# Graph layer and mixture of experts on one core: clears moved to ScalarE, bf16 degree sums, an earlier start on the y tiles

## The chip, the cores and the metric

The kernel runs on one core of a Trainium2 chip. The metric is the device time of one execution in microseconds.

## What is computed

For 1250 nodes with 1024 features and 40000 weighted edges, in float32:

```
xn  = layernorm(x)
w_out, w_in     = segment_sum(edge_weight, src), segment_sum(edge_weight, dst)
deg_out, deg_in = edge counts by src and by dst, at least 1
c   = edge_weight * rsqrt(w_out[src] * w_in[dst])
agg = segment_sum((xn * rsqrt(deg_out)[:, None])[src] * c[:, None], dst) * rsqrt(deg_in)[:, None]
x1  = x + relu(agg @ W + b) + linear_attention(xn @ W_qkv + b_qkv)
out = x1 + top-2 mixture of 8 experts(layernorm(x1))
```

The kernel turns the graph part round: it makes y = xn @ W first, gathers the edges into a dense matrix of weights between nodes (`adj`), and multiplies that with y. The factors that depend on the source node scale y, those of the target node scale the result.

## The kernel before, in words

Nodes are in 10 tiles (NT) of 125 (TT). Matrix products run as three fp32r products of a high and a low part each (`three`, L1218), so every operand is split: ScalarE writes the high part, VectorE the low part.

The stages in order are: layernorm and transposes; a placing of the edges; projections and linear attention in two halves; the y stage; aggregation with the residual, the second layernorm and the router's logits; the ranking of tokens; the experts.

**Edges.** VectorE makes a record of four floats per edge (`rec`: source and target within their tiles, both plus 1, and the weight split in two, L771 to L780) and a place for it, sorted by the pair of tiles (100 pairs). GpSimd writes the records to memory with 320 indirect DMAs (L682) while the projections run, and loads them back as `rl` in 416 chunks of 128 edges of one pair each (L688). Four chunks make a group, 104 groups (NGR).

**The y stage** has 20 row tiles (n): 10 node tiles for each half of the 1024 columns of y. A row tile is 8 slots of three matmuls (`row_tile`, L1266). From n = 2 on, the groups are laid among the slots by a fixed rule, `groups_at` (L386): group k goes to slot k * 144 // 104 of the 144 that are left, so that of thirteen groups eight stand in the slot next to the one before and five have a plain slot between. For each group k, with two sets of buffers and two pairs of PSUM banks in turn:

- VectorE makes the one-hots of the targets and of the sources, `ohd` and `ohs` (`one_hots`, L976), two groups ahead, then adds the sums of group k from PSUM to a window of `adj` (L997) whose place it reads from a table.
- ScalarE (`weighted`, L533) and GpSimd (L692) multiply `ohd` by the weights `wt` for two chunks each, giving `mvt`.
- TensorE (`chunk_group`, L1350) clears the two banks with two matmuls that write zeros (L1356), as soon as the sums of group k - 2 have been added; adds four degree columns per chunk, `ohd` against the records (L1361); and adds the weights themselves, `ohs` against `mvt` (L1369). The column in PSUM where a chunk's sums go is loaded into registers for four groups at a time (L1375).

ScalarE copies each finished row tile to `ty` (L554), from which SP stores it to memory (`in_two`, L380: two DMAs). At n = 9 the second half of W is split slot by slot, by ScalarE (L484) and VectorE (L816).

**Between the y stage and aggregation.** When the last group is added, VectorE sums degrees out of `adj` and makes the factors `nsc` (L1003 to L1027), ScalarE taking the square root. When the last store has landed, SP loads the y tiles into four buffers `yraw`, and ScalarE and VectorE split each into `y_hi` and `y_lo` with the source factor as scale (L572, L1031). The blocks of `adj` for a target tile are split without scale, in two halves of five blocks (`adj_hi`, `adj_hi_dve`, `adj_lo`).

**Aggregation** (`aggregate`, L1397): for each target tile, ten source tiles of six matmuls; at each source tile TensorE waits for its `y_lo`. It begins when the last row tile has been copied (`g_evac`). Behind it VectorE scales by the target's factor and goes on (`residual`, L1041).

The queue of SP works in its written order: stores of row tiles, the bias `bgb`, the wait for all stores, then the loads of y.

Of the kernel before, what the change touches and what calls it, by code (L numbers as in the profile page):

```python
# [5 lines left out]
F32 = mybir.dt.float32  # L6
# [35 lines left out]
RB = 4  # L42
MAGIC = 1.5 * 2.0**23
# [47 lines left out]
def build(nc, x, edges_c, w_c, wmain, bqkv, bg, wr_t, wpre, wgate, wpost, out, debug=None):  # L91
    with ExitStack() as ctx:
# [88 lines left out]
        rec = at(take(EC * 16), [TT, EC, 4], FR, "rec")  # L181
# [17 lines left out]
        rl = at(CST, [128, NCH, 4], FR, "rl")  # L199
        ohd = at(CST + 6656, [128, 2, CG, TT + 1], FR, "ohd")  # L200
        ohs = at(CST + 10688, [128, 2, CG, TT], F32, "ohs")
        mvt = at(CST + 14688, [128, 2, CG, 128], F32, "mvt")
        wt = at(CST + 18784, [128, NCH], F32, "wt")
# [4 lines left out]
        y_hi = at(A, [TT, NT, D], FR, "y_hi")  # L208
        y_lo = at(A + 40960, [TT, NT, D], FR, "y_lo")
        yraw = at(RAW, [TT, 4, D], F32, "yraw")  # L210
# [31 lines left out]
        wrt = at(o, [128, HC, NX], F32, "wrt")  # L242
# [11 lines left out]
        minus = at(EBO + 512, [128, NCH], FR, "minus")  # L254
# [5 lines left out]
        rec_d = dram("rec_d", [128 * NCH, 4], FR)  # L260
# [52 lines left out]
        wt_ok = sem("wt_ok")  # L313
# [7 lines left out]
        y_in = [sem(f"y_in{i}") for i in range(4)]  # L321
# [62 lines left out]
        SPOTS = 8 * (2 * NT - GT0)  # L384

        def groups_at(n, s):  # L386

            at_ = 8 * (n - GT0) + s
            return [k for k in range(NGR) if n >= GT0 and k * SPOTS // NGR == at_]

# [4 lines left out]
        def _(sp):  # L395
# [25 lines left out]
            for g in range(2):  # L421
                with sp.Fori(0, NT // 2) as it:
                    for c in range(2):
                        sp.wait_ge(g_evac, it * 2 + (g * NT + c + 1))
                        in_two(sp, y_v[:, it * 2 + c, g, :], ty[:, :], y_st[c])

            sp.wait_ge(g_evac, 2 * NT)
            sp.dma_start(bgb[:, :], bg.partition_broadcast(TT)).then_inc(bg_in, 16)
            for c in range(2):
                sp.wait_ge(y_st[c], 32 * NT)  # L430
                sp.wait_ge(sa_st[c], 64)
            for j in range(NT):
                if j >= 4:
                    sp.wait_ge(yl_ok, j - 3)
                in_two(sp, yraw[:, j % 4, :], yt_v[:, j, :], y_in[j % 4])
# [39 lines left out]
        def _(act):  # L475
# [57 lines left out]
            def weighted(k):  # L533

                act.wait_ge(ohd_ok, k + 1)
                for c in range(CG // 2):
                    act.activation(mvt[:, k % 2, c, 0:TT + 1], ohd[:, k % 2, c, :].bitcast(F32), ACT.Copy,  # L537
                                   scale=wt[:, k * CG + c:k * CG + c + 1]).then_inc(mva_ok, 1)
# [1008 lines left out]
```

## Time and profile before

| | us |
|---|---|
| median of three runs (1683.57 to 1688.08) | 1686.37 |
| the profiled execution | 1688.36 |
| its span, first to last instruction | 1686.2 |
| TensorE busy in it | 1459.1 |
| VectorE busy | 938.0 |
| GpSimd busy | 670.1 |
| ScalarE busy | 383.9 |

The mean granted TensorE clock is 0.933 of full speed. PE is TensorE's matmuls, PEld its weight loads, PEldq what its queue does itself; DVE is VectorE, ACT ScalarE, POOL GpSimd, SP the engine that only issues DMAs here. A share in square brackets behind a row is the engine's idle time before it, with what ended it. Matmul durations include the time through the array, so successive ones overlap; what one costs is read from the distance of the starts.

### The profile page before, as it was taken

What the parts mean: (1) busy time and instruction counts of PE and PEld (TensorE: products, weight loads), DVE (VectorE), ACT (ScalarE), POOL (GpSimd) and SP (SyncE); (2) the same over time, 40 slices, a digit from 0 to 9 for tenths busy, and PEclk for the clock granted to TensorE, in tenths of its full rate; (3) what the DMA queues carried; (4) which work ended last, traced back from release to release, by engine and by line L of the source; (5) the groups of instructions that cost most, each with busy time, mean ns of one, the idle gap of its engine ahead of it and who ended that gap; (6) DMA issues with size and microseconds to landing.
All of it is one profiled execution on the core that took longest, in us unless ns stands there. A gap on an engine that the chain in (4) does not pass through costs nothing.

```text
span 1686.2 us, 22781 instructions
## 1 busy us (share of the span) xinstructions
PE 1459.1 (87%) x7788; PEld 1218.8 (72%) x7788; DVE 938.0 (56%) x1866; ACT 383.9 (23%) x769; POOL 670.1 (40%) x579
## 2 busy tenths in 40 slices
PE   2489989879988699999996999770999999999996
PEld 2367878767878577777774787640978988988984
DVE  7956556556453566776666554484164265356341
ACT  2112011212021122332223000112143243334220
POOL 1688778888787033333331111025021230231210
PEclk9999999989999799999998999755899999999998
DMA  4343233333233300000007343306265575584541
GB/s 143 63 65 52 3 52 34 45 53 52 3 52 33 113 13 14 20 19 14 19 13 189 122 126 117 123 1 202 65 214 142 152 232 146 148 245 138 160 126 33
DMA packets 194285, 149.96 MB, mean 89 GB/s; under 512 B 143290, under 2 KB 154178, under 8 KB 194209
## 3 DMA queue, kind: packets, MB, share of 16 engines
q1 hardware_dynamic: 45400, 108.64, 20.7%
q0 software_dynamic: 146800, 38.82, 14.6%
q10 hardware_dynamic: 2009, 1.51, 0.3%
q8 instruction: 46, 0.75, 0.2%
q14 instruction: 30, 0.25, 0.1%
HBM read 116.24 MB, written 34.91 MB: 90 GB/s over the span
## 4 chain that ended last, share of the span: by engine, by line
PE 76%; DVE 12%; DMA 5%; issue 4%; ACT 1%; POOL 1%; ACTq 0%; SPq 0%; POOLq 0%; DVEq 0%; PEldq 0%
PE P L1220 19%; PE P L1221 19%; PE P L1222 19%; PE P L1369 6%; PE P L1361 3%; PE P L1356 2%; PE P L1463 1%; PE P L1422 1%; DMA bq<-bqkv 1%; DMA yraw<-y_d 1%; PE P L1285 1%; DVE s_lo L816 1%; DVE hits L1140 1%; PE P L1299 1%; DMA attn_d<-sa 1%
## 5 line engine op out<-in xcount | busy, mean ns | idle before, releaser
L682 POOL DMA_INDIRECT rec_d<-rec,place_e x320 | 401.4, 1254 | 138.5 <-issue 138.5
L1220 PE MATMUL P<-s_hi,xt_hi 128*125 128x512 f32 x480 | 205.5, 428 | 3.9 <-DVE s_lo L816 3.9
L1221 PE MATMUL P<-s_lo,xt_hi 128*125 128x512 f32 x480 | 193.4, 403 | 0.0
L692 POOL TENSOR_TENSOR mvt<-ohd,wt 128x252 f32<-128x252 f32 x104 | 101.3, 974 | 230.4 <-DVE ohd L979 230.4
L1222 PE MATMUL P<-s_hi,xt_lo 128*125 128x512 f32 x480 | 192.8, 402 | 0.0
L1220 PE MATMUL P<-ex_hi,s_hi 128*128 128x392 f32 x512 | 176.6, 345 | 5.1 <-PE P L1222 5.1
L1221 PE MATMUL P<-ex_lo,s_hi 128*128 128x392 f32 x512 | 175.2, 342 | 0.0
L1222 PE MATMUL P<-ex_hi,s_lo 128*128 128x392 f32 x512 | 174.5, 341 | 0.0
L750 POOL DMA_INDIRECT out<-arow,places_tok x32 | 41.3, 1290 | 334.8 <-DVE arow L1191 308.4
L1180 DVE TENSOR_TENSOR gf<-sg,P 128x392 f32<-128x392 f32 x32 | 18.0, 563 | 205.8 <-ACT sg L622 205.8
L604 ACT CAST s_hi<-raw 128x512 fp32r<-128x512 f32 x192 | 107.3, 621 | 78.5 <-DMA raw<-wgate 47.3
L1175 DVE TENSOR_TENSOR s_lo<-raw,s_hi 128x512 fp32r<-128x512 f32 x192 | 121.9, 688 | 3.9 <-ACT s_hi L604 3.7
L979 DVE TENSOR_TENSOR ohd<-iota,rl 128x500 fp32r<-128x500 f32 x104 | 71.0, 683 | 91.9 <-PE P L1369 91.6
L537 ACT ACTIVATE mvt<-ohd,wt 128x126 f32<-128x126 f32 x208 | 71.9, 393 | 201.5 <-DVE ohd L979 201.5
L1369 PE MATMUL P<-mvt,ohs 128*125 128x128 f32 x832 | 117.2, 284 | 0.0
L1222 PEld LDWEIGHTS P<-s_hi,xt_lo 128*125 128x125 f32 x480 | 91.7, 191 | 23.5
L1220 PEld LDWEIGHTS P<-s_hi,xt_hi 128*125 128x125 f32 x480 | 92.5, 193 | 21.3 <-DVE xt_lo L838 4.2
L1221 PEld LDWEIGHTS P<-s_lo,xt_hi 128*125 128x125 f32 x480 | 92.3, 192 | 17.0
L1220 PE MATMUL P<-s_hi,g_hi 128*98 128x512 f32 x256 | 103.7, 405 | 0.3 <-PE P L1222 0.3
L1220 PEld LDWEIGHTS P<-ex_hi,s_hi 128*128 128x128 f32 x512 | 96.7, 189 | 8.3 <-issue 8.3
L1221 PE MATMUL P<-s_lo,g_hi 128*98 128x512 f32 x256 | 100.6, 393 | 0.0
L1222 PE MATMUL P<-s_hi,g_lo 128*98 128x512 f32 x256 | 100.4, 392 | 0.0
(242 smaller groups left out, 2826.2 us busy)
## 6 DMA issues: line engine op xcount, KB each, us to landing
raw<-wmain SPq DMA_DIRECT2D x32, 512.0 KB, 5.7
raw<-wpre SPq DMA_DIRECT2D x32, 512.0 KB, 5.4
raw<-wgate SPq DMA_DIRECT2D x32, 512.0 KB, 4.3
raw<-wpost SPq DMA_DIRECT2D x32, 512.0 KB, 4.7
rec_d<-rec,place_e POOLq DMA_INDIRECT x320, 2.6
attn_d<-sa SPq DMA_DIRECT2D x8, 625.0 KB
xin<-x SPq DMA_DIRECT2D x10, 448.0 KB
y_d<-ty SPq DMA_DIRECT2D x20, 224.0 KB
```

Of the source, the lines that this page charges most:

```text
L537: act.activation(mvt[:, k % 2, c, 0:TT + 1], ohd[:, k % 2, c, :].bitcast(F32), ACT.Copy, scale=wt[:, k * CG + c:k * CG + c + 1]).then_inc( ...
L604: act.copy(dst[:, s, :], raw[:, s, :]).then_inc(hi_ok, 1)
L682: pool.indirect_dma_start(out=rec_d, out_offset=bass.IndirectOffsetOnAxis(ap=place_e[:, k:k + 1], axis=0), in_=rec[:, k, :], in_offset=Non ...
L692: nc.gpsimd.tensor_tensor(mvt[:, k % 2, 2:CG, 0:TT + 1], ohd[:, k % 2, 2:CG, :].bitcast(F32), wt[:, k * CG + 2:(k + 1) * CG, None].broadca ...
L750: pool.indirect_dma_start(out=out, out_offset=place(e, a, 1), in_=arow[a][:, :], in_offset=None, bounds_check=T - 1, oob_is_err=False).the ...
L979: v.tensor_tensor(oh[:, k % 2, :, 0:TT], iota[:, None, :].broadcast_to([128, CG, TT]), rl[:, k * CG:(k + 1) * CG, a:a + 1].bitcast(F32).br ...
L1175: v.tensor_tensor(lo[:, q, :], raw[:, q, :], hi[:, q, :].bitcast(F32), ALU.subtract).then_inc(lo_ok, 1)
L1220: mm(out, lh, rh, start=first, stop=False)
L1221: mm(out, lh, rl_, start=False, stop=False)
L1222: return mm(out, ll, rh, start=False, stop=last)
L1361: mm(flat[0:TT, low + TT + 3:][:, bass.ds(spot[c], 4)], ohd[:, p, c, 0:TT], rl[:, k * CG + c, :], start=False, stop=True, skip_group_check ...
L1369: ins = mm(flat[0:TT, low:][:, bass.ds(spot[c], 128)], ohs[:, p, c, :], mvt[:, p, c, :], start=False, stop=True, skip_group_check=True)
```

## The change

- The clearing matmuls remain for groups 0 and 1 alone. From then on ScalarE clears a pair of banks with a copy from a block of zeros (`cleared`) when its sums have been added, and TensorE waits for that (`zero_ok`).
- The records are eight bf16 numbers: the fp32 weight as it is in two of them, the weight in three bf16 parts, target, source, 0. GpSimd makes the weight parts. `ohd` is bf16 with 128 columns, so that the degree sums are bf16 matmuls of 128 weight columns. The weights are read as fp32 from the records, and the pass that made `wt` is left out.
- VectorE's order for a group is: one-hot of targets, addition, one-hot of sources.
- The groups are laid into 136 slots, so that the last row tile (n = 19) has none.
- The source factor goes on `adj` instead of y: ten scaled blocks per target tile, high parts by ScalarE for all tiles, low parts by VectorE.
- The y tiles are taken in the order 1, 0, 2, 3, ..., through three buffers. The first three are loaded behind the store of n = 13; tile 1 is split at n = 15 and 16, tile 0 at n = 18, into places of their own. ScalarE makes the factors' square roots and scales the ten blocks of the first target tile before it copies row tile 19.

```
-        SPOTS = 8 * (2 * NT - GT0)
+        SPOTS = 8 * (2 * NT - 1 - GT0)
...
+            for i in range(NT):
+                n = NT + i
+                sp.wait_ge(g_evac, n + 1)
+                in_two(sp, y_v[:, i, 1, :], ty[:, :], y_st[n % 2])
+                if i == 3:
+                    sp.wait_ge(lo_ok, 8 * NG)
+                    sp.wait_ge(y_st[0], 32 * (NT // 2 + 2))
+                    sp.wait_ge(y_st[1], 32 * (NT // 2 + 1))
+                    for q in range(YB):
+                        y_load(q)
             sp.dma_start(bgb[:, :], bg.partition_broadcast(TT)).then_inc(bg_in, 16)
             for c in range(2):
                 sp.wait_ge(y_st[c], 32 * NT)
+            for q in range(YB, NT):
+                sp.wait_ge(yl_ok, q - YB + 1)
+                y_load(q)
...
+            def cleared(k):
+
+                act.wait_ge(adj_sum, k + 3)
+                act.copy(P[:, 4 + 2 * (k % 2):6 + 2 * (k % 2), 0:2 * BW],
+                         blank_w[:, None, :].broadcast_to([128, 2, 2 * BW])).then_inc(zero_ok, 1)
+
+            def y_high(q):
+
+                act.wait_ge(y_in[q % YB], 32 * (q // YB + 1))
+                act.copy(y_part(0, YSEQ[q]), yraw[q % YB][:, :]).then_inc(yh_ok, 1)
+
+            def adj_hi(i, j):
+
+                act.activation(w_hi[:, j, :], adj[:, bass.ds(i * (NT * BW) + j * BW, TT)], ACT.Copy,
+                               scale=nsc[:, 0, j:j + 1]).then_inc(wh_ok, 1)
...
                         if k + 1 < NGR:
                             weighted(k + 1)
+                        if 1 <= k < NGR - 1:
+                            cleared(k - 1)
...
                 act.copy(ty[:, :], P[0:TT, n % 4, :]).then_inc(g_evac, 1)
+                if n == EARLY:
+                    y_high(0)
+                if n == 2 * NT - 2:
+                    act.wait_ge(ch_mm, NGR)
+                    y_high(1)
+                    act.activation(rstd[:, 0:1], ones[0:TT, 0:1], ACT.Sqrt).then_inc(act_step, 1)
+                    act.wait_ge(nrm_ok, 1)
+                    act.activation(nrm[:, :, :], nrm[:, :, :], ACT.Sqrt).then_inc(nrm_sq, 1)
+                    act.wait_ge(nsc_ok, 1)
+                    for j in range(NT):
+                        adj_hi(0, j)
...
+            act.wait_ge(w_used, 8 * NG)
+            for q in range(2, NT):
+                y_high(q)
...
+            pool.wait_ge(edges_in, 64)
+            nc.gpsimd.tensor_copy(rec_b[:, :, 0:2].bitcast(F32), wc[:, :, None])
+            nc.gpsimd.memset(rec_b[:, :, 7:8], 0.0)
+            steps.then(nc.gpsimd.tensor_copy(rec_b[:, :, 2], wc[:, :]))
+            steps.then(nc.gpsimd.tensor_tensor(wc[:, :], wc[:, :], rec_b[:, :, 2], ALU.subtract))
+            steps.then(nc.gpsimd.tensor_copy(rec_b[:, :, 3], wc[:, :]))
+            nc.gpsimd.tensor_tensor(rec_b[:, :, 4], wc[:, :], rec_b[:, :, 3], ALU.subtract).then_inc(rec_w, 1)
...
                         if k + 2 < NGR:
-                            one_hots(k + 2)
+                            one_hot(k + 2, 5, ohd, ohd_ok)
                         blocks = adj[:, bass.ds(first[k % RB], CG * BW)].rearrange("p (b c) -> p b c", b=2)
                         dve.wait_ge(adj_sum, k + 2)
                         v.tensor_tensor(blocks, blocks, P[0:TT, 4 + 2 * (k % 2):6 + 2 * (k % 2), 0:2 * BW], ALU.add).then_inc(adj_sum, 1)
+                        if k + 2 < NGR:
+                            one_hot(k + 2, 6, ohs, ohs_ok)
...
+                if n == EARLY + 1:
+                    y_low(0)
...
+            def adj_lo(i):
+
+                for j in range(NT):
+                    dve.wait_ge(wh_ok, i * NT + (j + 1))
+                    v.scalar_tensor_tensor(out=w_lo[:, j, :], in0=adj[:, bass.ds(i * (NT * BW) + j * BW, TT)],
+                                           scalar=nsc[:, 0, j:j + 1], in1=w_hi[:, j, :].bitcast(F32),
+                                           op0=ALU.mult, op1=ALU.subtract).then_inc(wl_ok, 1)
...
-                pe.wait_ge(adj_sum, k + 1)
-                for b in range(2):
-                    mm(P[0:TT, 4 + 2 * p + b, 0:2 * BW], lower[0:1, 0:TT].bitcast(BF16)[:, 0:TT],
+                if k < 2:
+                    pe.wait_ge(adj_sum, 2)
+                    for b in range(2):
+                        mm(P[:, 4 + 2 * p + b, 0:2 * BW], lower[0:1, 0:TT].bitcast(BF16)[:, 0:128],
...
+                else:
+                    pe.wait_ge(zero_ok, k - 1)
                 pe.wait_ge(ohd_ok, k + 1)
                 for c in range(CG):
-                    mm(flat[0:TT, low + TT + 3:][:, bass.ds(spot[c], 4)], ohd[:, p, c, 0:TT], rl[:, k * CG + c, :],
+                    mm(flat[:, low + TT + 3:][:, bass.ds(spot[c], 4)], ohd[:, p, c, :], rl_b[:, k * CG + c, 2:6],
                        start=False, stop=True, skip_group_check=True)
```

## Rows read from the trace of the kernel before

**Rows 1.** The page's chain that ended last, shares of the span by engine.

```profile
PE 76%; DVE 12%; DMA 5%; issue 4%; ACT 1%; POOL 1%; ACTq 0%; SPq 0%; POOLq 0%; DVEq 0%; PEldq 0%
```

**Rows 2.** Busy time by stage: start:end length, busy per engine (x instructions), PEclk, DMA share, GB/s.

```profile
589.20:886.20 297.00, 296.04 (x1885) 228.64 (x1885) 201.80 (x321) 84.54 (x233) 101.30 (x104) 0.99 0.05 16
886.20:899.80 13.60, 0.05 (x1) 0.00 (x0) 5.64 (x19) 5.17 (x8) 0.00 (x0) 0.70 0.70 191
899.80:920.00 20.20, 17.59 (x60) 12.49 (x60) 13.06 (x12) 9.77 (x9) 0.12 (x1) 0.87 0.96 244
```

**Rows 3.** Order of time around one group: start us, us, engine, line, operation.

```profile
658.57 0.47 PE L1220 MATMUL P<-s_hi,xt_hi 128*125 128x512 f32 x1
...
659.34 0.40 PE L1220 MATMUL P<-s_hi,xt_hi 128*125 128x512 f32 x1
...
659.81 0.40 PE L1222 MATMUL P<-s_hi,xt_lo 128*125 128x512 f32 x1
...
660.14 0.19 PEld L1356 LDWEIGHTS P<-ones,lower 1*125 1x125 bf16 x2 [0.37 <-issue]
...
660.50 0.51 PEld L1361 LDWEIGHTS P<-rl,ohd 128*125 128x125 f32 x4 [0.18 <-issue]
...
660.93 0.95 PEld L1369 LDWEIGHTS P<-mvt,ohs 128*125 128x125 f32 x8
...
661.83 0.48 PE L1220 MATMUL P<-s_hi,xt_hi 128*125 128x512 f32 x1
...
662.12 0.68 DVE L979 TENSOR_TENSOR ohd<-iota,rl 128x500 fp32r<-128x500 f32 x1 [1.38 <-PE P L1369]
...
662.71 0.67 DVE L979 TENSOR_TENSOR ohs<-iota,rl 128x500 f32<-128x500 f32 x1
...
663.30 0.70 DVE L997 TENSOR_TENSOR adj<-adj,P 125x528 f32 x1
```

**Rows 4.** Groups of instructions by line and shape: busy us, mean ns, idle before.

```profile
L537 ACT ACTIVATE mvt<-ohd,wt 128x126 f32<-128x126 f32 x208 | 71.9, 393 | 201.5 <-DVE ohd L979 201.5
...
L816 DVE TENSOR_TENSOR s_lo<-raw,s_hi 128x512 fp32r<-128x512 f32 x64 | 41.1, 690 | 5.7 <-ACT s_hi L484 5.5
...
L484 ACT CAST s_hi<-raw 128x512 fp32r<-128x512 f32 x64 | 36.8, 618 | 133.0 <-PE P L1222 122.3 <-DMA raw<-wmain 9.3 <-PEq L1319 0.3
```

**Rows 5.** Order of time on TensorE where bf16 pairs follow fp32r matmuls.

```profile
200.91 0.73 PE L1245 MATMUL P<-bkt_oh,tri 125*125 125x100 bf16 x10
201.48 0.42 PE L1247 MATMUL P<-upto,last 125*125 125x100 f32 x2
```

**Rows 6.** TensorE's queue, by line: address loads of the stage; address computations of one group.

```profile
L1375 PEldq TENSOR_LOAD <-poff x26: 1101/1103/1294, 574.5 to 873.0; - x26
...
L1361 PEldq FUSED_REGOPS  x4: 46/46/46, 660.8 to 661.2; - x4
```

**Rows 7.** Order of time between the last y tile and the aggregation.

```profile
886.29 0.59 ACT L554 COPY ty<-P 125x512 f32<-125x512 f32 x1 [5.12 <-PE P L1222]
...
889.49 20.21 SPq L382 DMA_DIRECT2D yraw<-y_d  x20
...
890.88 0.28 DVE L1027 RECIPROCAL nsc<-nsc 125x20 f32<-125x20 f32 x1
...
897.29 1.15 ACT L572 ACTIVATE y_hi<-yraw,nsc 125x1024 fp32r<-125x1024 f32 x1 [7.55 <-DMA yraw<-y_d]
...
916.95 1.28 DVE L1031 SCALAR_TENSOR_TENSOR y_lo<-yraw,nsc,y_hi 125x1024 fp32r<-125x1024 f32 x1 [0.79 <-ACT y_hi L572]
```

**Rows 8.** Order of time, operations that leave VectorE, and GpSimd's first product.

```profile
19.39 0.46 DVE L778 CAST rec<-wc 125x320 fp32r<-125x320 f32 x1
19.88 0.74 DVE L779 TENSOR_TENSOR rec<-wc,rec 125x320 fp32r<-125x320 f32 x1
...
589.18 0.89 DVE L974 TENSOR_TENSOR wt<-rl 128x416 f32<-128x416 f32 x1
...
590.82 0.90 POOL L692 TENSOR_TENSOR mvt<-ohd,wt 128x252 f32<-128x252 f32 x1 [41.08 <-DVE ohd L979]
```

More of the change, by code:

```diff
@@ L42 @@
 RB = 4
+YSEQ = [1, 0] + list(range(2, NT))
+YB = 3
+EARLY = 15
 MAGIC = 1.5 * 2.0**23
@@ L180, in build @@
         CST = o
-        rec = at(take(EC * 16), [TT, EC, 4], FR, "rec")
+        rec_b = at(take(EC * 16), [TT, EC, 8], BF16, "rec_b")
         place_e = at(take(EC * 4), [TT, EC], I32, "place_e")
@@ L206, in build @@
         assert NCH * 16 <= 6656 and CST + 24864 <= EBO + 4096
-        y_hi = at(A, [TT, NT, D], FR, "y_hi")
-        y_lo = at(A + 40960, [TT, NT, D], FR, "y_lo")
-        yraw = at(RAW, [TT, 4, D], F32, "yraw")
+        y_hi = at(A, [TT, NT - 2, D], FR, "y_hi")
+        y_lo = at(A + 32768, [TT, NT - 2, D], FR, "y_lo")
+        y0 = at(CST + 10080, [TT, 2, D], FR, "y0")
+        y1 = at(RAW + 8192, [TT, 2, D], FR, "y1")
+        yraw = [at(off, [TT, D], F32, f"yraw{b}") for b, off in enumerate((RAW, RAW + 4096, CST + 18272))]
         w_hi = at(CST, [TT, NT, TT], FR, "w_hi")
@@ L320, in build @@
         nsc_ok = sem("nsc_ok")
-        y_in = [sem(f"y_in{i}") for i in range(4)]
+        y_in = [sem(f"y_in{i}") for i in range(YB)]
         yh_ok = sem("yh_ok")
@@ L389, in groups_at, with y_part @@
             return [k for k in range(NGR) if n >= GT0 and k * SPOTS // NGR == at_]
+        def y_part(part, j):
+            if j < 2:
+                return (y0, y1)[j][:, part, :]
+            return (y_hi, y_lo)[part][:, j - 2, :]
         block = ctx.enter_context(nc.Block())
@@ L420, in _, with y_load @@
             load_group(7)
[L421 to L427, printed above, removed]
+            def y_load(q):
+                in_two(sp, yraw[q % YB][:, :], yt_v[:, YSEQ[q], :], y_in[q % YB])
+            with sp.Fori(0, NT // 2) as it:
+                for c in range(2):
+                    sp.wait_ge(g_evac, it * 2 + (c + 1))
+                    in_two(sp, y_v[:, it * 2 + c, 0, :], ty[:, :], y_st[c])
+            for i in range(NT):
[8 more added lines that the diff above has]
+                        y_load(q)
             sp.dma_start(bgb[:, :], bg.partition_broadcast(TT)).then_inc(bg_in, 16)
@@ L430, in _ @@
                 sp.wait_ge(y_st[c], 32 * NT)
+            for q in range(YB, NT):
+                sp.wait_ge(yl_ok, q - YB + 1)
+                y_load(q)
+            for c in range(2):
                 sp.wait_ge(sa_st[c], 64)
[L432 to L435, printed above, removed]
             for c in range(2):
@@ L583, in _ @@
             root(0)
-            with act.Fori(0, NT - 1) as i:
+            with act.Fori(0, NT - 2) as i:
+                for h in range(2):
+                    adj_hi_half(i + 2, h, i * 2 + (h + 3))
                 h2_out(i)
                 root(i + 1)
+            h2_out(NT - 2)
+            root(NT - 1)
             h2_out(NT - 1)
@@ L1053, in _ @@
                 for c in range(2):
[L1054 to L1056 removed]
+                    adj_lo(it * 2 + (c + 1))
                     residual(it * 2 + c, c, it * 2 + (c + 1), st)
[L1058 to L1060 removed]
+            adj_lo(NT - 1)
             for c in range(2):
```

127 lines of the change are left out of this document (51 added, 76 removed).

## Prediction

> **What bounds the kernel now.** I read the chain of waits first: three quarters of it is TensorE [rows 1], so the question is what TensorE does and where it stands still. The busy time by stage answers it. In the 297.0 us in which 18 of the 20 y tiles run with the 104 edge groups between them, TensorE is busy 296.0 us; in the 13.6 us behind the last y tile it does nothing; in the next 20.2 us, the first aggregation, it is busy 17.6 us [rows 2]. The change lies in these three stretches.
>
> The order of time shows what a group costs [rows 3]. A slot is three matmuls of 512 columns; slots start at 658.57 and 659.34, and with a group behind the second the next starts at 661.83. Two slots and one group are 3.26 us; within a slot first and third matmul start 0.47 apart (659.34, 659.81), so a plain slot is three of some 0.23, 0.69, and a group 3.26 - 1.38 = 1.88. Check: 144 slots of 0.69 and 104 groups (26 address loads [rows 6] of four each) of 1.88 are 294.9 us, against 297.0 measured. Inside the group: the pair that clears the sum's banks begins at 660.14, its array 0.10 idle after the slot (659.34 + 0.69 = 660.03); the four degree pairs begin at 660.50, the four weight products at 660.93, the next slot at 661.83. So 0.10 + 0.36 for clearing, 0.43 for degrees, 0.90 for products, and 0.08 with which the next slot starts late.
>
> VectorE is no bound there: two one-hots and the addition start 0.59 apart at 662.12, 662.71 and 663.30, some 1.9 us per group ending with 0.70, and it waited 1.38 us before [rows 3].
>
> **Part 1, clears by ScalarE.** 102 of 104 clearing pairs leave TensorE: 0.36 each. The 0.10 of idle ahead stands only at the narrow clearing matmul; where bf16 pairs with full rows follow fp32r matmuls, their ten start at once [rows 5]. I take it as gone; if it stays, 10 us are lost. Gain 102 x 0.46 = 46.9.
>
> The price is a wait. ScalarE gets a copy of 528 elements per group. No row shows it writing PSUM; the nearest are its 512-element conversion at 618 ns [rows 4], which gives 0.64 at 528, and its 1024-element one at 1.15 [rows 7], the ends being 0.6 and 1.15. I take 0.64. Queued behind the clear on ScalarE are the next group's two weight products (393 ns each [rows 4]) and every eighth slot the y copy; together about 1.4 us per group, under the 1.9 that a group and its slot take. TensorE waits for the clear two groups on. That loop is: end of products to VectorE's start 0.29 (661.83 to 662.12), one-hot 0.60, addition 0.70 (which the change moves ahead of the second one-hot), clear 0.64, four degree pairs leaving the queue in about 0.44 [rows 6], products 0.90: 3.57 us for two groups, plus four handovers. The array needs 2 x 1.91 = 3.82 where groups stand in adjacent slots (below). It is close, not over.
>
> **Part 2, bf16 sums.** The degree pairs become bf16, with 128 weight columns. Ten bf16 pairs with 125 weight columns take 0.57 us (200.91 to 201.48 [rows 5]), 0.057 each, against 0.43 / 4 = 0.108. Gain 104 x 0.20 = 20.8. The Trainium skill, page "TensorE: Matmul & The Clock Gate", section "LDWEIGHTS (loading the stationary operand)", prices a weight load by its columns at 1.2 GHz whatever the type; by that a pair would stay at some 0.107 and this term would be nothing. The bf16 rows disagree with it, and the sum goes by the rows.
>
> A group is then 0.23 + 0.90 + 0.08 = 1.21, with its slot 1.90. TensorE's queue now counts: each fourth group it loads addresses for 1.10 us, 26 times, and the four address computations are about 0.13 apart [rows 6], while the clear releases the queue later than the addition did. Two such sets and the load are some 2.1 us of queue against 1.9 of array. I charge 0.35 per load, 9 us; the ends are none and the whole 1.10, 0 to 29.
>
> In tile 9 VectorE also makes eight low parts (690 ns each [rows 4]): 1.8 + 0.69 per slot with a group, 0.6 over the array, six groups: 3 us lost. The early y tile puts one 1.15 us conversion on ScalarE and one of about 1.28 on VectorE (both as in [rows 7]) among the groups: 1.5 us lost. GpSimd's product (0.90 [rows 8]) keeps its shape and is needed more than 1 us later: nothing, and if it slowed by more than that, the loop above would lengthen by the rest.
>
> **Part 3, records and weights.** Two conversions leave VectorE's opening chain, 0.46 + 0.74 [rows 8]: 1.2 us gained, as VectorE is what the chain runs through there. Their six successors go to GpSimd ahead of the scatters; GpSimd stands idle 41.08 us before its first product [rows 8], which covers them. The weight sum (0.89 [rows 8]) goes from before the first one-hot, two small memsets come: 0.6 gained.
>
> **Part 4, the tail.** Packing the groups into 136 slots instead of 144 costs TensorE nothing; it ends them 5.5 us before the last y tile does. Now: the y copy at 886.29, degree factors at 890.88 + 0.28, loads issued from 889.49, first y part at 897.29, last low part at 916.95 [rows 7]. After: the factors come about 0.8 us ahead of the tile's end; but ScalarE then scales ten blocks (0.35 each by the 126-element row, 393 ns [rows 4] less overlap) before it copies the last y tile, so that copy ends 3.3 us behind the tile instead of 0.7. All stores must land before the remaining seven tiles are read: issue at 3.3 + 2.6 = 5.9, first part at + 7.8 = 13.7. Ten tiles came 2.05 us apart through four buffers; through three I take 2.4: 6 x 2.4 = 14.4, then 2.5 for both parts and 1.7 for the last six matmuls: 32.3 against 33.8 us now (886.2 to 920.0 [rows 2]). Gain 1.5, between 6 gained and 3 lost. The scalings of the later tiles (3.5 us each on ScalarE, on VectorE the like in place of conversions) lie beside 60 matmuls of 0.23, 13.8 us: nothing.
>
> **Sum.** 46.9 + 20.8 - 9 - 3 - 1.5 + 1.2 + 0.6 + 1.5 = 57.5 us off the profiled 1688.36: 1630.9. That execution stands 2.0 above the median shown, so I predict 1629. Its own range is 1618 to 1642.
>
> **Rivals.** (a) The array alone is the limit: the queue's 9 us are hidden and the degree pairs come cheaper still, at half of 0.057, 104 x 0.11 = 11 more: 1609. For: the slots without a group let the queue get ahead. Against: the 1.10 us loads. The Trainium skill, same page, section "Weight-path perf modes — Fast Weight Load (FWL) and DoubleRow", says that weights of 128 columns in a type other than fp32 load about twice as fast; no row here has 128 bf16 columns, so it can't be checked.
> (b) Only the clearing matmuls' own time is gained: lead idle kept (10) and pairs not faster (20.8), with 4 of the 9 us of queue cost hidden by the longer array time: 57.5 - 10 - 21 + 4 = 30, 1656. For: the 0.18 idle before the degree pairs [rows 3] may belong to their wait and not to the array. A clear of 1.15 instead of 0.64 comes to the same: 0.51 / 2 per group, 104 times, 27 us.
> (c) Slower: the clear paces the groups. Every microsecond by which it is longer stretches the two-group loop by as much, 0.5 us per group, 52 in all. From 0.64 + 57.5 / 52 = 1.75 us the gain is gone; at 2.3 the kernel is at 1686 + 29 = 1715. Against: no ScalarE row of half a thousand elements is near it.
> (d) Nothing gained: the time goes over into the tail or to VectorE, whose 1.9 us per group is only a little below the array's; it would have to grow by half.
>
> **How the numbers follow.** Forecast 0.62, (a) 0.12, (b) 0.19, (c) 0.04, (d) 0.03. The range takes in (a)'s 1609 and (b)'s 1656: 1608 to 1657. A measurement of this kernel tells about 0.3%, 5 us, from no change. Faster is the forecast, (a) and (b), 0.93; same (d), 0.03; slower (c), 0.04.
>
> **What would show it.** Right: four clearing matmuls left; ScalarE's clear near 0.64; degree pairs 0.06 apart or less with no idle ahead; adjacent slots with a group about 2.0 apart; some 240 us for the grouped stage, tile 9 the longest. In the tail: y copy about 3 us behind the tile's end, parts 2.4 apart, first aggregation ended some 32 us behind. Wrong: TensorE waiting for the clear at most groups, with slots over 2.2 apart, or idle ahead of the degree pairs as before.

## The result and the profile after

The changed kernel takes 1635.87 us, the median of four executions (1635.66 to 1639.37), against 1687.22 for the kernel before on the same chip: ratio 0.9703, interval 0.9681 to 0.9725. The forecast of 1629 us was 0.4% low; faster was right, and the time lies in the forecast's own range of 1618 to 1642. The terms behind it did not hold as well as their sum.

The page's chain that ended last, by engine, answers to [rows 1]: TensorE's share fell from 76 to 72%, VectorE's rose from 12 to 15%.

```profile
PE 72%; DVE 15%; DMA 5%; issue 4%; ACT 2%; POOL 1%; ACTq 0%; SPq 0%; DVEq 0%; POOLq 0%; PEldq 0%
```

The busy time by stage (columns as in [rows 2]): the y tiles with groups, the gap behind the last tile, the first aggregation.

```profile
592.00:833.00 241.00, 233.33 (x1681) 183.90 (x1681) 205.98 (x346) 143.06 (x345) 64.07 (x104) 0.99 0.09 26
833.00:835.10 2.10, 0.17 (x2) 0.02 (x1) 1.94 (x7) 2.10 (x8) 0.00 (x0) 1.00 0.00 0
835.10:867.10 32.00, 19.69 (x60) 13.83 (x60) 11.03 (x13) 9.66 (x13) 1.12 (x1) 0.73 0.76 200
```

297 us became 241, near the 240 forecast. TensorE is no longer busy throughout (233 of 241), and VectorE is busy 206 of 241 where it was 202 of 297: the place has a second engine close to its limit. The idle 13.6 us behind the last tile went into the aggregation, which now starts 2.1 us behind the tile and then waits for parts of y.

The order of time around two groups answers to [rows 3]: start us, us, engine, line, operation.

```profile
612.83 0.55 PE L1419 MATMUL P<-rl_b,ohd 128*128 128x4 bf16 x4 [0.18 <-DVE ohd L1035]
613.43 1.13 PE L1427 MATMUL P<-mvt,ohs 128*125 128x128 f32 x8
614.32 0.47 PE L1275 MATMUL P<-s_hi,xt_hi 128*125 128x512 f32 x1
614.87 0.39 PE L1277 MATMUL P<-s_hi,xt_lo 128*125 128x512 f32 x1
615.10 0.25 PE L1419 MATMUL P<-rl_b,ohd 128*128 128x4 bf16 x4
615.20 0.70 DVE L1059 TENSOR_TENSOR adj<-adj,P 125x528 f32 x1
615.21 1.12 PE L1427 MATMUL P<-mvt,ohs 128*125 128x128 f32 x8
615.82 0.70 DVE L1035 TENSOR_TENSOR ohs<-iota,rl_b 128x500 f32<-128x500 f32 x1
615.93 0.60 ACT L566 CAST P<-blank_w 128x528 f32<-128x528 bf16 x1
616.09 0.48 PE L1275 MATMUL P<-s_hi,xt_hi 128*125 128x512 f32 x1
616.44 0.67 DVE L1035 TENSOR_TENSOR ohd<-iota,rl_b 128x500 bf16<-128x500 f32 x1
617.02 0.69 DVE L1059 TENSOR_TENSOR adj<-adj,P 125x528 f32 x1
```

The second group is undisturbed. Slot (614.32 to 615.10) and group (to 616.09) take 1.77 us together, forecast 1.90: the lead idle is gone (614.87 + 0.23 = 615.10), the four degree pairs take 0.11 (615.10 to 615.21), not 0.23, the products 0.88. The clear is 0.60, forecast 0.64. But VectorE's addition, source one-hot and target one-hot now stand without a gap from 615.20 to the next addition at 617.02: 1.82 us, more than the array's 1.77. The first group is another matter: its four pairs are spread over 0.60 us (612.83 to 613.43), because ahead of them the queue had its address load (its number, 8, is a multiple of four; the load began at 610.6 and took 1.57 us).

So I read the pace off the starts of the 104 additions, and sort the intervals by two things: whether the next group stands in the next slot or has an empty slot between, and whether its number is a multiple of four, where addresses are loaded. Means in us, worked out from the order of time, one row for each kernel (the experiments are below):

| kernel | next slot, multiple of 4 | next slot, others | empty slot, multiple of 4 | empty slot, others | sum of 103 |
|---|---|---|---|---|---|
| before | 2.57 | 2.57 | 3.27 | 3.23 | 290.8 |
| changed (second run) | 2.53 | 1.94 | 2.92 | 2.50 | 230.7 |
| clears on TensorE | 2.36 | 2.18 | 2.88 | 2.89 | 249.8 |
| addresses singly | 2.05 | 1.97 | 2.46 | 2.51 | 220.5 |
| clear of 1024 | 2.66 | 2.11 | 2.93 | 2.51 | 242.3 |
| 125 columns | 2.45 | 1.95 | 2.92 | 2.58 | 231.9 |
| half one-hots | 2.46 | 1.92 | 2.93 | 2.50 | 228.4 |
| best (four edits) | 2.05 | 1.96 | 2.47 | 2.51 | 220.5 |

Before, all adjacent groups were alike: the array paced them. In the changed kernel every fourth is 0.4 to 0.6 longer, and the other adjacent ones are of two kinds: in the profiled first run, outside tile 9, 32 of 1.82 to 1.85 us and 18 of 2.02 to 2.18. (Before has eight more empty slots, 5.5 us; without them its sum is 285.2.)

### The profile page after: what moved, and what is told of

It reads as the page before. It is cut to its first block, busy times and chain, and to the rows that moved or that the text cites. A ratio compares the mean times of both kernels' runs of the same rounds, so it can differ in the third digit from the quotient of the medians.

```text
span 1634.1 us, 22963 instructions
## 1 busy us (share of the span) xinstructions
PE 1399.1 (86%) x7584; PEld 1175.7 (72%) x7584; DVE 941.2 (58%) x1925; ACT 465.7 (29%) x969; POOL 643.7 (39%) x585
## 4 chain that ended last, share of the span: by engine, by line
PE 72%; DVE 15%; DMA 5%; issue 4%; ACT 2%; POOL 1%; ACTq 0%; SPq 0%; DVEq 0%; POOLq 0%; PEldq 0%
PE P L1275 20%; PE P L1276 19%; PE P L1277 19%; PE P L1427 6%; PE P L1520 2%; DVE s_lo L871 1%; PE P L1479 1%; DMA bq<-bqkv 1%; DMA yraw<-y_d 1%; PE P L1340 1%; PE P L1419 1%; DVE hits L1195 1%; PE P L1354 1%; DMA attn_d<-sa 1%; PE P L1300 1%
## 5 line engine op out<-in xcount | busy, mean ns | idle before, releaser
L740 POOL DMA_INDIRECT rec_d<-rec_b,place_e x320 | 404.6, 1264 | 133.2 <-issue 133.2
L749 POOL TENSOR_TENSOR mvt<-ohd,rl_b 128x252 f32<-128x252 bf16 x104 | 64.1, 616 | 199.1 <-DVE ohd L1035 199.1
L1427 PEld LDWEIGHTS P<-mvt,ohs 128*125 128x125 f32 x832 | 99.5, 189 | 6.8 <-issue 1.6
L560 ACT ACTIVATE mvt<-ohd,rl_b 128x126 f32<-128x126 bf16 x208 | 71.9, 393 | 99.5 <-DVE ohd L1035 98.9
```

Of the source, the lines that this page charges most:

```text
L740: pool.indirect_dma_start(out=rec_d, out_offset=bass.IndirectOffsetOnAxis(ap=place_e[:, k:k + 1], axis=0), in_=rec_b[:, k, :].bitcast(F32) ...
L749: nc.gpsimd.tensor_tensor(mvt[:, k % 2, 2:CG, 0:TT + 1], ohd[:, k % 2, 2:CG, 0:TT + 1], rl_b[:, k * CG + 2:(k + 1) * CG, 0:2].bitcast(F32) ...
L1427: ins = mm(flat[0:TT, low:][:, bass.ds(spot[c], 128)], ohs[:, p, c, :], mvt[:, p, c, :], start=False, stop=True, skip_group_check=True)
```

## The experiments

**Addresses one group at a time.**

```
-            spots = [pe.alloc_register(f"spot{k}") for k in range(RB * CG)]
+            RP = 1
+            spots = [pe.alloc_register(f"spot{k}") for k in range(RP * CG)]
...
-                pe.reg_load(spots, poff[0:1, k * CG:(k + RB) * CG])
+                pe.reg_load(spots, poff[0:1, k * CG:(k + RP) * CG])
...
-                        if k % RB == 0:
+                        if k % RP == 0:
                             spot[:] = spots_of(k)
-                        chunk_group(k, spot[CG * (k % RB):CG * (k % RB + 1)])
+                        chunk_group(k, spot[CG * (k % RP):CG * (k % RP + 1)])
```

> The changed kernel, but TensorE's queue loads the addresses of one group at a time (104 loads of 4 registers) instead of four groups at once (26 loads of 16, 1.10 us each in the trace of after). VectorE's queue loads 4 registers in 0.34 us in that trace; TensorE's should be about the same. In after, additions of groups in adjacent slots follow each other in 1.82 to 2.06 us, but in 2.52 where the group's number is a multiple of four; with an empty slot between, 2.47 and 2.95. Theory: the extra 0.6 is the 1.10 us load on TensorE's queue; each fourth interval falls to about 1.9 (2.5 with an empty slot), 25 times 0.6 is 15 us, time about 1621. Rival 1: the extra belongs to VectorE's own load of the windows, which falls on the same groups; every fourth interval stays 2.5, time 1636. Rival 2: the queue is full at every group; then all intervals grow by 0.3 while each fourth falls, time 1636 to 1645.

1618.02 us (1615.49 to 1625.48), ratio 0.9608 (0.9574 to 0.9641). The loads on TensorE's queue, in the changed kernel and here:

```profile
L1433 PEldq TENSOR_LOAD <-poff x26: 1101/1105/1682, 577.4 to 817.0; - x26
```

```profile
L1434 PEldq TENSOR_LOAD <-poff x104: 327/332/882, 571.0 to 807.2; - x104
```

104 loads of 0.33 are 34 us of queue where 26 of 1.10 were 29, yet the kernel is faster: a load costs only what does not fit between two groups. Every fourth interval falls from 2.53 to 2.05, and from 2.92 to 2.46. The stage gains 10 us (230.7 - 220.5), not the 15 expected: apart from one of the last groups, for which no one-hots are left to make, no interval falls below VectorE's 1.82, many stay near 2.05, and the groups next after a multiple of four rise from 1.92 to 2.02, each now with a load of its own ahead. The median gained 18; the profiled execution had a higher clock ahead of the stage (below), so 10 is what the trace gives to the edit.

**VectorE's window loads at other groups.**

```
-                        if k % RB == 0:
-                            dve.reg_load(window, woff[0:1, k:k + RB])
+                        if k == 0 or k % RB == 2:
+                            some = window[0:2] if k in (0, NGR - 2) else window
+                            dve.reg_load(some, woff[0:1, k:k + len(some)])
```

> The changed kernel, but VectorE's queue loads the windows of four groups at the groups whose number leaves 2 when divided by four, so that its loads (0.34 us) and TensorE's (1.10 us) no longer fall on the same group. Theory (TensorE's queue): the 2.5 us intervals stay where they are, at the multiples of four; time 1636 within 2. Rival (VectorE's load): the long intervals move to the groups that leave 2, and the multiples of four fall to about 1.9; time about 1636 too, so the trace decides. Both share the cost: both places are about 2.2.

1630.93 us (1629.98 to 1638.78). The long intervals stay at the multiples of four (2.52 and 2.95); the groups whose number leaves 2 when divided by four, where VectorE's load now stands, stay at 1.91 and 2.49. So no cost of VectorE's load shows, and the long intervals are not its doing; with the run before, they belong to TensorE's load.

**Clears back on TensorE.**

```
-                if k < 2:
-                    pe.wait_ge(adj_sum, 2)
-                    for b in range(2):
-                        mm(P[:, 4 + 2 * p + b, 0:2 * BW], lower[0:1, 0:TT].bitcast(BF16)[:, 0:128],
...
-                else:
-                    pe.wait_ge(zero_ok, k - 1)
+                pe.wait_ge(adj_sum, max(2, k + 1))
+                for b in range(2):
+                    mm(P[:, 4 + 2 * p + b, 0:2 * BW], lower[0:1, 0:TT].bitcast(BF16)[:, 0:128],
...
```

> The changed kernel with part 1 undone: TensorE clears the sum's banks for every group with a pair of one-row matmuls, as before, and ScalarE's clears are gone. The forecast's price, 0.46 each on the array, 102 times: 47 us more, 1683. Theory from the trace of after: the array is not what paces adjacent groups there; a group with its clear is 1.06 + 0.46 = 1.52 on the array, 2.21 with its slot, against 1.82 to 2.06 now; some 53 adjacent intervals grow by about 0.3, 31 with an empty slot by 0.46, those with an address load hardly: 30 to 34 us more, 1666 to 1670. Rival: without the wait for ScalarE the queue is released earlier, and less than 25 us are lost, under 1661.

1649.64 us (1643.49 to 1650.95), ratio 0.9775 (0.9745 to 0.9806): only 14 us more than the changed kernel. In the order of time the clearing pair has its old price: idle from 662.40 (662.17 + 0.23), pair from 662.50, degree pairs from 662.83, products from 662.94.

```profile
662.17 0.40 PE L1275 MATMUL P<-s_hi,xt_lo 128*125 128x512 f32 x1
662.50 0.39 PE L1409 MATMUL P<-ones,lower 1*128 1x264 bf16 x2
662.83 0.25 PE L1414 MATMUL P<-rl_b,ohd 128*128 128x4 bf16 x4
662.94 1.12 PE L1422 MATMUL P<-mvt,ohs 128*125 128x128 f32 x8
663.81 0.47 PE L1273 MATMUL P<-s_hi,xt_hi 128*125 128x512 f32 x1
```

Intervals with an empty slot grow by 0.4 to 2.89 and adjacent ones to 2.18, as the array's sum says (0.42 more than 1.77): here the array paces again. But those with a load shrink, from 2.53 to 2.36: in the longer group the load is mostly hidden (2.36 against 2.18). The stage is 19.1 us longer (249.8 - 230.7). So the theory's 30 was too much, and the rival's bound held. Whether the loads are hidden by the longer group alone, or also because the queue waits for the addition and no longer for the clear behind it, this run doesn't separate.

**A longer clear.**

```
-                act.copy(P[:, 4 + 2 * (k % 2):6 + 2 * (k % 2), 0:2 * BW],
-                         blank_w[:, None, :].broadcast_to([128, 2, 2 * BW])).then_inc(zero_ok, 1)
+                act.copy(P[:, 4 + 2 * (k % 2):6 + 2 * (k % 2), :].rearrange("p b (h n) -> p (b h) n", h=2),
+                         blank_w[:, None, 0:256].broadcast_to([128, 4, 256])).then_inc(zero_ok, 1)
```

> The changed kernel, but ScalarE's clear also covers the unused rest of the two banks: 1024 elements instead of 528, 1.15 us by the forecast's row instead of 0.60. The forecast's loop of two groups says that every microsecond of clear costs 0.5 us per group: 0.55 x 0.5 x 102 is 28 us more, 1659 to 1664. Rival: the loop has slack, since VectorE or TensorE's queue paces the groups: two groups take 4.1 us on the mean in after, and the handovers of the loop with a 0.60 us clear sum to some 3.8; then only 0.55 less 0.3 counts, half of it per group, 13 us at most, 1636 to 1649.

```profile
L566 ACT CAST P<-blank_w x102: 1000/1017/1018, 595.5 to 834.1; 128x1024 f32<-128x1024 bf16 x102
```

1644.99 us (1644.28 to 1647.08). The clear became 0.41 longer, 1.02; the stage grew by 11.6 us (242.3 - 230.7), 0.28 per group for each microsecond of clear and not the 0.5 of the forecast's loop, which by 0.41 would be 21 us. The growth is not spread evenly. The 18 intervals of 2.02 to 2.18 go from 2.06 to 2.47 on the mean, by the whole 0.41: there the loop through the clear is what paces, most often at the last group before an empty slot. Of the 32 near 1.82, 23 stay at 1.81 to 1.83, and the intervals with an empty slot stay too (2.51): there the clear has slack.

**125 weight columns.**

```
-                    mm(flat[:, low + TT + 3:][:, bass.ds(spot[c], 4)], ohd[:, p, c, :], rl_b[:, k * CG + c, 2:6],
+                    mm(flat[0:TT, low + TT + 3:][:, bass.ds(spot[c], 4)], ohd[:, p, c, 0:TT], rl_b[:, k * CG + c, 2:6],
```

> The changed kernel, with 125 weight columns instead of 128 in the four bf16 degree pairs of a group (the three columns left out hold zeros). In after the four pairs take 0.10 to 0.11 us. Theory: the 128 columns are what makes a pair 0.025; with 125 it is the 0.057 that the ten bf16 pairs of the kernel before showed, four take 0.23, groups with an empty slot behind go from 2.47 to 2.6 us, adjacent ones from 1.82 to about 1.88, and the time rises by 6 to 12 us over the changed kernel's 1631 to 1636. Rival: bf16 alone is what counts; the four stay at 0.10 and the time within 3.

```profile
612.19 0.34 PE L1419 MATMUL P<-rl_b,ohd 128*125 128x4 bf16 x4
612.39 1.12 PE L1427 MATMUL P<-mvt,ohs 128*125 128x128 f32 x8
```

1634.6 us (1633.49 to 1639.65). Four pairs take 0.20, 0.05 each, where 128 columns take 0.11. So both are at work: the type halves the 0.108 of the fp32r pairs [rows 3], three more columns halve it again. The time does not show it, but the intervals do: with an empty slot, where the array paces, 2.50 becomes 2.58, and of the 32 near 1.82 all but two become 1.84 to 1.87, because there the array's 1.77 + 0.09 = 1.86 now passes VectorE's 1.82. Elsewhere, at the loads and in the loop through the clear, the array is not what paces.

**Half of the source one-hots left out.**

```
-                            one_hot(k + 2, 6, ohs, ohs_ok)
+                            v.tensor_tensor(ohs[:, k % 2, 0:2, 0:TT], iota[:, None, :].broadcast_to([128, 2, TT]),
+                                            rl_b[:, (k + 2) * CG:(k + 2) * CG + 2, 6:7].broadcast_to([128, 2, TT]),
+                                            ALU.is_equal).then_inc(ohs_ok, 1)
```

> The changed kernel, with the source one-hots of two of a group's four chunks left out from the third group on (their buffers keep old values): VectorE has 0.3 us less per group. Theory: between address loads VectorE paces the adjacent groups, its three operations being 1.82 us back to back; then these intervals fall from 1.82 to what the array needs, 0.69 for the slot and 1.06 for the group, 1.75; 4 to 6 us off, 1630 to 1632. Rival: TensorE's queue paces them too, and 1.82 only looks like VectorE; intervals stay at 1.82 and the time within 2 of 1636.

1632.18 us (1623.42 to 1634.04). Most of the 32 intervals near 1.82 fall to 1.75 to 1.78, the array's pace: VectorE did pace them. But most of the 18 longer ones rise, to 2.07 to 2.16, and all 72 adjacent ones together gain only 2.4 us (150.4 to 148.0), too little to show in the time. Where it paces, VectorE costs 0.05 per group; it is one limit of several that lie within 0.3 us of one another.

**The opening: records late, records on VectorE.**

```
             pool.wait_ge(edges_in, 64)
+            pool.wait_ge(ohb_ok, 2)
             nc.gpsimd.tensor_copy(rec_b[:, :, 0:2].bitcast(F32), wc[:, :, None])
```

> The changed kernel, but GpSimd builds the records only when both of VectorE's large opening one-hots are done. In after VectorE's 0.33 us operations last 0.95 to 2.18 us while GpSimd builds, and the first large one-hot starts at 19.44 us against 12.59 in before. Theory: running beside GpSimd stretches them; the one-hot starts at 12.6 again, the first low part of the rows near 28 instead of 34, the first key features near 110 instead of 115.5, and the time falls by 5 to 6 us. Rival 1: GpSimd's building, moved beside the row statistics, stretches these as much; the one-hot starts at 12.6 but the first low part stays near 33 and the time within 2. Rival 2: VectorE's operations are longer because they write bf16 records; the one-hot stays at 19.4.

The order of time on VectorE at the start, first in before, then in the changed kernel:

```profile
9.99 0.33 DVE L765 TENSOR_SCALAR tc<-tc 125x320 f32<-125x320 f32 x1
10.35 0.73 DVE L771 SCALAR_TENSOR_TENSOR rec<-tc,ec 125x320 fp32r<-125x320 f32 x1
12.59 3.49 DVE L776 TENSOR_TENSOR oh_s<-iota,tc 125x3200 bf16<-125x3200 f32 x1
21.43 1.29 DVE L822 BATCH_NORM_STATS2 stats<-xin 125x6 f32<-125x512 f32 x2
28.22 1.19 DVE L838 TENSOR_TENSOR xt_lo<-P,xt_hi 128x1000 fp32r<-128x1000 f32 x1
```

```profile
10.06 2.18 DVE L822 TENSOR_SCALAR tc<-tc 125x320 f32<-125x320 f32 x1
11.65 2.05 POOL L730 CAST rec_b<-wc 125x320 bf16<-125x320 f32 x1
12.27 2.25 DVE L828 SCALAR_TENSOR_TENSOR rec_b<-tc,ec 125x320 bf16<-125x320 f32 x1
19.44 3.47 DVE L833 TENSOR_TENSOR oh_s<-iota,tc 125x3200 bf16<-125x3200 f32 x1
27.27 1.25 DVE L877 BATCH_NORM_STATS2 stats<-xin 125x6 f32<-125x512 f32 x2
34.03 1.19 DVE L893 TENSOR_TENSOR xt_lo<-P,xt_hi 128x1000 fp32r<-128x1000 f32 x1
```

and with the records late:

```profile
10.19 0.33 DVE L823 TENSOR_SCALAR tc<-tc 125x320 f32<-125x320 f32 x1
10.55 1.59 DVE L829 SCALAR_TENSOR_TENSOR rec_b<-tc,ec 125x320 bf16<-125x320 f32 x1
14.51 3.47 DVE L834 TENSOR_TENSOR oh_s<-iota,tc 125x3200 bf16<-125x3200 f32 x1
21.79 2.75 DVE L839 TENSOR_SCALAR rec_b<-rec_b 125x640 bf16<-125x640 bf16 x1
24.21 1.24 DVE L878 BATCH_NORM_STATS2 stats<-xin 125x6 f32<-125x512 f32 x2
31.44 1.19 DVE L894 TENSOR_TENSOR xt_lo<-P,xt_hi 128x1000 fp32r<-128x1000 f32 x1
```

The last row of each is the first low part of the normalised rows (`xt_lo`). The run took 1630.22 us (1625.88 to 1632.79). All three readings have a share. Beside GpSimd the same operation of VectorE lasts 2.18 instead of 0.33; with GpSimd waiting it is 0.33 again, so the one-hot starts 4.9 us earlier. Another 1.9 stay: the remainders, now written as bf16 into the records, take 1.59 with nothing beside them, where they took 0.73. And the late records stretch what they then run beside, the conversion L839 (0.89 in the changed kernel) to 2.75; the row statistics keep their 1.24. On balance the statistics start 3.1 us earlier, and the first low part comes at 31.44. The Trainium skill, page "GPSIMD Engine Reference", section "Key points", says that GpSimd shares its ways into SBUF with VectorE, and that they contend where VectorE's instruction runs in a two-port performance mode or has two SBUF inputs. The rows agree for two inputs: the remainders, which read `tc` and `ec`, go from 1.59 alone to 2.25 beside GpSimd, and the row statistics, with one input, are not stretched. The operation that goes from 0.33 to 2.18 has one input too; whether it ran in a two-port mode, no row shows.

```
+            v.tensor_copy(rec_b[:, :, 0:2].bitcast(F32), wc[:, :, None])
+            v.memset(rec_b[:, :, 7:8], 0.0)
+            steps.then(v.tensor_copy(rec_b[:, :, 2], wc[:, :]))
+            steps.then(v.tensor_tensor(wc[:, :], wc[:, :], rec_b[:, :, 2], ALU.subtract))
+            steps.then(v.tensor_copy(rec_b[:, :, 3], wc[:, :]))
+            v.tensor_tensor(rec_b[:, :, 4], wc[:, :], rec_b[:, :, 3], ALU.subtract).then_inc(rec_w, 1)
             v.tensor_copy(iotab[:, :], iota[0:TT, 0:NB])
...
-            nc.gpsimd.tensor_copy(rec_b[:, :, 0:2].bitcast(F32), wc[:, :, None])
...
```

> The changed kernel with the six record operations back on VectorE, behind its two large one-hots. Theory: VectorE's operations keep their own lengths (the one-hot starts at 14.5 as with the late records), but six operations of 0.4 to 1.6 us, some 5 in all, stand ahead of the row statistics: the first low part of the rows near 33 to 34 us, as in the changed kernel; moving the records to GpSimd beside them was worth nothing, and the time is within 3 of the changed kernel's. Rival: the operations cost 1.2 us as the forecast took from the old records, the first low part is near 30, and the time 4 lower.

1636.74 us (1633.93 to 1639.19); the one-hot starts at 14.61 and the statistics at 28.05, 0.8 later than in the changed kernel. The six operations take 5.5 us there (21.41 to 26.88), where the two that they replace took 1.2 [rows 8]. Against six operations this dear on VectorE, the move to GpSimd was worth 0.8 us.

**The changed kernel again.**

> The changed kernel itself once more, to see how far its executions lie apart. Its first run gave 1635.9, a kernel that differs only in where VectorE loads windows gave 1630.9, and the first y tile's copy came anywhere between 569.1 and 576.7 us in kernels with the same code up to there. Theory: that spread is the granted clock between 100 and 570 us, and the median lies between 1630 and 1637; the first low part of the rows stays at 34 us and the additions stay 2.5 us apart at every fourth group.

1635.26 us (1629.64 to 1638.72), ratio 0.9691 (0.9668 to 0.9714). Executions of one code differ by some 9 us, and by the trace much of it goes with the granted clock ahead of the stage. Busy time from 95 to 200 us, in the changed kernel's first run and with addresses singly, whose code is the same up to there (the clock stands third from the end):

```profile
95.00:200.00 105.00, 98.70 (x478) 79.93 (x479) 60.55 (x129) 17.10 (x29) 84.89 (x67) 0.97 0.22 48
```

```profile
95.00:200.00 105.00, 99.14 (x492) 80.12 (x492) 63.58 (x133) 17.10 (x29) 84.89 (x67) 1.00 0.22 48
```

From 400 to 570 us the clock is 0.92 and 0.95. The first y tile's copy then starts at 575.6 and 569.1. Effects of a few microseconds are therefore read here from intervals, not from medians.

**Three edits, and four.** In the first, addresses singly, records late, and the last y copy ahead of the ten scalings:

```
-                    act.wait_ge(nsc_ok, 1)
-                    for j in range(NT):
-                        adj_hi(0, j)
...
+            act.wait_ge(nsc_ok, 1)
+            for j in range(NT):
+                adj_hi(0, j)
             act.wait_ge(w_used, 8 * NG)
```

> The changed kernel with three edits together: TensorE loads addresses one group at a time (1618 alone), GpSimd builds the records after VectorE's opening one-hots, and ScalarE copies the last y tile before it scales the first ten adjacency blocks. Theory: the gains add up, 1618 less 5 to 6 from the opening less 1 from the tail (the last copy about 1 us behind its tile instead of 2, loads that much earlier): 1611. Rival: the opening's gain is absorbed, 1617.

1618.18 us (1613.14 to 1622.47), ratio 0.9601 (0.9576 to 0.9625): no better than the addresses alone. Its trace has the gains, 220.6 in the stage and the statistics at 23.93, but the first y tile's copy comes at 575.7 all the same: the granted clock was 0.50 from 28 to 95 us and 0.95 from 95 to 200, where the addresses alone had 1.00 in both.

```
-                v.scalar_tensor_tensor(out=rec_b[:, :, 6 - a], in0=tc[:, a, :], scalar=-float(TT), in1=ec[:, a, :],
+                v.scalar_tensor_tensor(out=ec[:, a, :].bitcast(F32), in0=tc[:, a, :], scalar=-float(TT), in1=ec[:, a, :],
...
-            v.tensor_scalar(rec_b[:, :, 5:7], rec_b[:, :, 5:7], 1.0, None, ALU.add)
+            for a in range(2):
+                ins = v.tensor_scalar(rec_b[:, :, 6 - a], ec[:, a, :].bitcast(F32), 1.0, None, ALU.add)
+            ins.then_inc(ohb_ok, 1)
...
+            pool.wait_ge(ohb_ok, 3)
```

> As the three edits together (addresses one group at a time, records late, last y copy first), and in the opening VectorE's remainders go to a 32-bit buffer and are converted into the records afterwards, GpSimd starting only behind that. Theory: the two remainder operations fall from 1.59 to 0.73 us and the conversion no longer lasts 2.75; the first one-hot starts at 12.6, the first low part of the rows near 29 instead of 34, and the time is 1611 to 1616. Rival: the granted clock's spread of some 7 us hides it; 1618.

```profile
10.46 0.49 DVE L829 SCALAR_TENSOR_TENSOR ec<-tc,ec 125x320 f32<-125x320 f32 x1
12.40 3.48 DVE L834 TENSOR_TENSOR oh_s<-iota,tc 125x3200 bf16<-125x3200 f32 x1
19.69 1.59 DVE L840 TENSOR_SCALAR rec_b<-ec 125x320 bf16<-125x320 f32 x2
20.90 1.22 DVE L880 BATCH_NORM_STATS2 stats<-xin 125x6 f32<-125x512 f32 x2
28.89 1.18 DVE L896 TENSOR_TENSOR xt_lo<-P,xt_hi 128x1000 fp32r<-128x1000 f32 x1
```

1615.49 us (1615.06 to 1620.23), ratio 0.9581 (0.9562 to 0.9599): this version beats both kernels, the changed one by 20 us. The opening is nearly as early as in before (statistics at 20.90, there 21.43; first low part at 28.89, there 28.22). Of the 20 between the two profiled spans, 4.2 are gained by the first y tile's copy (opening and clock), 10.2 from there to the end of the last tile, 4.6 in the tail (below), and 1.0 behind it.

## Why the prediction was right, and where it was not

**Faster, and the stage as a whole.** Forecast for the stage: 46.9 + 20.8 - 9 - 3 - 1.5 = 54.2 us (the 0.6 of the weight sum lies ahead of the first group). Measured in the intervals: 285.2 - 230.7 = 54.5. That the two agree is luck, since the terms were off in opposite directions: the pairs gave 35.4 instead of 20.8, the clears 19.1 instead of 46.9 less 9.

**Degree pairs: mis-sized, 33 to 35 instead of 20.8.** The step took the bf16 row with 125 weight columns (and 100 moving columns, where the degree pairs have 4), 0.057, for pairs with 128 columns. They take 0.11 / 4. From the 0.43 before it is 0.32 per group, 33 us, and the intervals show 35.4 between before and the changed kernel with clears on TensorE (285.2 - 249.8). The rule that rival (a) quoted, the Trainium skill's "TensorE: Matmul & The Clock Gate", section "Weight-path perf modes — Fast Weight Load (FWL) and DoubleRow", agrees with the runs: 0.05 at 125 columns, 0.027 at 128.

**Clears: right on the array, mis-sized in the time.** Lead idle and pair did leave the array (0.42 per group in the experiment, 43 us in all), and the copy takes 0.60. But the stage gained 19, because by then the array was no longer what paced. The array's pace is 1.77 with the next slot and 2.46 with an empty one between, 0.42 more with clears on TensorE. With those clears the intervals sum to 3 us above it, in the changed kernel to 27. By the intervals of its profiled first run, 15.6 of the 27 stand at the 23 groups with an address load outside tile 9, 3.7 in tile 9, 5.3 at the 18 intervals of 2.02 to 2.18, 1.7 at the 32 near 1.82, and 0.4 at the rest.

So the loads cost more than the 9 charged, though taking them singly gives back only 10.2. And two terms stood at nothing that were not. The loop through the clear, 3.57 us and four handovers, was set against 3.82 us of array for two groups and called "close, not over"; VectorE's 1.9 us per group was called no bound. With the pairs rightly sized the array needs 2 x 1.77 = 3.54 for two groups, less than the loop, and 1.77 is less than VectorE's 1.82: both comparisons would have come out the other way. The longer clear shows the loop at the 18, the half one-hots show VectorE at the 32; VectorE's share is small.

**Tile 9** came as forecast: intervals of 2.42 and 3.02 where others have 1.9 and 2.47, 3.7 us in all (forecast 3; its own 0.6 times six groups is 3.6), and that tile is the longest, 15.1 us from copy to copy where the stage's mean is 13.6. **The early y tile** was charged 1.5; the groups 84 to 94 beside it take 0.5 to 0.8 us more, in the two runs, than the same places of the pattern 52 groups earlier.

**The opening: the step that failed.** "Their six successors go to GpSimd ahead of the scatters; GpSimd stands idle 41.08 us before its first product, which covers them." The idle time did cover GpSimd's work, but not what this work does to VectorE: 1.2 us of gain became 5.8 of loss (first low part of the rows at 34.0, before at 28.2). How much of this reaches the end is not shown to the microsecond, as the clock ahead of the stage differs from one execution to the next: at the first y tile's copy the changed kernel is 2.9 us behind (575.57 against 572.65). From there to the end of the last tile it gains 56.1, the tail loses 0.3 and the rest 0.8, together the 52.1 between the two spans, where 57.5 was forecast. That the opening's miss of 7.0 (1.2 + 5.8) equals the distance from 1629 to 1635.9 is chance. The idle row was also the wrong one, as it stands at 590 us and the records are made at 10 to 18. And the remainders' change to bf16, 1.9 us, was not costed at all.

**The tail: nothing gained in the profiled execution, where 1.5 was forecast.** The order of time at its end, answering to [rows 7]:

```profile
832.75 0.40 PE L1277 MATMUL P<-s_hi,xt_lo 128*125 128x512 f32 x1
834.47 0.56 ACT L594 COPY ty<-P 125x512 f32<-125x512 f32 x1
847.38 3.42 ACT L572 CAST y_hi<-yraw 125x1024 fp32r<-125x1024 f32 x3 [11.40 <-DMA yraw<-y_d]
861.95 1.04 ACT L572 CAST y_hi<-yraw 125x1024 fp32r<-125x1024 f32 x1 [3.37 <-DMA yraw<-y_d]
863.03 1.23 DVE L1042 TENSOR_TENSOR y_lo<-yraw,y_hi 125x1024 fp32r<-125x1024 f32 x1 [3.19 <-ACT y_hi L572]
864.31 0.79 PE L1275 MATMUL P<-y_hi,w_hi 125*125 125x512 f32 x1 [2.76 <-DVE y_lo L1042]
866.61 0.63 PE L1277 MATMUL P<-y_hi,w_lo 125*125 125x512 f32 x1
```

The tile ends at 832.98, its copy at 835.03: 2.1 us behind, forecast 3.3, as the scalings begin 1.1 us before the tile ends. Yet the first part comes 14.4 us behind the tile (forecast 13.7) and the last one 29.0, with parts 2.4 apart on the mean, as forecast. The last six matmuls then run 0.43 apart, at the lower of the clock's two levels (1.2 GHz; the granted clock is 0.67 of full speed on the mean from 862.0 to 867.1 us), behind an idle of 2.76: the end is 34.1 us behind the tile, before 33.8, forecast 32.3. In the changed kernel's second run those six are 0.23 apart and the end is 32.9 behind. The eight experiments with the same order at the tail end 31.3 to 33.5 behind, so the forecast's 32.3 is about what most executions show; of before there is only one trace. With the copy ahead of the scalings (the two versions with several edits) the last part is converted 26.5 and 25.6 us behind the tile, with the other order 27.4 to 29.7, mean 28.7. The copy itself comes 1.3 us earlier; where the rest of the 2.6 comes from, the runs do not separate.

**Rivals.** (a) the array alone: its cheap pairs came, its pace did not. (b) fell: pairs faster, lead idle gone. (c) fell as a whole, since the longer clear costs about half of what the loop said, but its mechanism holds at 18 groups. (d) fell.

## What to carry to other kernels

When work leaves the engine that bounds a stage, compute the new pace of every other engine, of every queue with its loads, and of every loop of waits from engine to engine, per unit of the loop, and take the greatest; gains beyond it don't add up. A register load shows only in what does not fit between two bursts, so several short ones can cost less than one long one. Idle time of GpSimd is not free for work on SBUF while VectorE runs a chain that something waits for: look at what VectorE does in the same microseconds.

## What the runs showed that was not expected

- The same operation of VectorE on 320 elements: 0.33 us alone, 2.18 beside GpSimd's conversions; the row statistics are not touched (1.24 to 1.29).
- The same remainder of 320 elements: 0.49 us into a dense 32-bit buffer, 0.73 into fp32r records, 1.59 into bf16 records.
- GpSimd's product of 252 elements fell from 0.97 us on the mean to 0.62 with a bf16 one-hot and weights read from the records (which of the two does it was not tried):

```profile
L749 POOL TENSOR_TENSOR mvt<-ohd,rl_b 128x252 f32<-128x252 bf16 x104 | 64.1, 616 | 199.1 <-DVE ohd L1035 199.1
```

- Four matmuls of 4 columns with bf16 weights: 0.20 us at 125 weight columns, 0.11 at 128.
